# The last pair's second tile in another PSUM bank, and a new order of VectorE's work on pairs 1 to 3

**Profiler page.** How to read it: one execution, slowest core, us unless ns; L and a number is a source line. 1 busy time by engine, 2 the same in 40 slices (tenths; PEclk the granted TensorE clock), 3 DMA queues, 4 the chain that set the end, 5 groups by cost and what they waited for, 6 DMA issues and landing times.

```text
span 67.8 us, 1150 instructions; the slowest of 8 cores (66.7 to 67.8 us)
## 1 busy us (share of the span) xinstructions
PE 61.0 (90%) x377; PEld 51.1 (75%) x377; DVE 52.0 (77%) x153; ACT 37.6 (55%) x67; POOL 27.1 (40%) x33
## 2 busy tenths in 40 slices
PE   3996497999999999999999999999999999899900
PEld 1341496888889874599889787999999999799800
DVE  4437398899999958975586999598989999835950
ACT  0440359998857799696993296999165005320000
POOL 3104747740000029307193059379499440030400
PEclk9999999999999999999999999999999999999999
DMA  0596197899974000000000000000000000900045
GB/s 0 150 235 211 67 314 209 290 324 265 254 268 178 0 10 0 0 0 0 0 5 0 0 0 0 10 0 0 0 0 0 0 0 0 308 11 0 5 140 170
DMA packets 3014, 5.80 MB, mean 86 GB/s; under 512 B 432, under 2 KB 2480, under 8 KB 2880
## 3 DMA queue, kind: packets, MB, share of 16 engines
q1 hardware_dynamic: 2400, 5.13, 24.6%
q10 hardware_dynamic: 576, 0.52, 2.4%
q0 software_dynamic: 32, 0.07, 1.1%
HBM read 4.68 MB, written 1.05 MB: 84 GB/s over the span
## 4 chain that ended last, share of the span: by engine, by line
PE 64%; DVE 15%; DMA 6%; issue 4%; ACT 4%; POOL 2%; DVEq 1%; POOLq 0%; ACTq 0%
PE ps_bank L1029 13%; PE ps_bank L946 13%; PE ps_bank L990 6%; DMA x_sb<-x 6%; PE ps_bank L1118 5%; PE ps_bank L1010 4%; DVE x_sb L794 4%; PE ps_bank L1013 3%; PE ps_bank L1016 3%; PE ps_bank L960 3%; DVE u L815 3%; PE ps_bank L1043 2%; DVE x_sb L826 2%; PE ps_bank L978 2%; DVE z_stats L802 2%
## 5 line engine op out<-in xcount | busy, mean ns | idle before, releaser
L307 POOL TENSOR_TENSOR hm_lo<-hm,hm_hi 128x512 fp32r<-128x512 f32 (+1 forms) x10 | 13.7, 1382 | 9.4 <-ACT hm_hi L420 9.4
L946 PE MATMUL ps_bank<-w_hi,hm_hi 128*128 128x256 f32 x40 | 11.6, 294 | 0.2 <-ACT ps_bank L470 0.2
L1029 PE MATMUL ps_bank<-xm,w_sb 128*128 128x256 f32 x40 | 9.7, 383 | 0.0
L946 PE MATMUL ps_bank<-w_lo,hm_hi 128*128 128x256 f32 x32 | 9.0, 280 | 0.0
L946 PE MATMUL ps_bank<-w_hi,hm_lo 128*128 128x256 f32 x32 | 9.0, 280 | 0.0
L946 PEld LDWEIGHTS ps_bank<-w_hi,hm_hi 128*128 128x128 f32 x40 | 7.5, 188 | 0.8 <-issue 0.4
L1029 PEld LDWEIGHTS ps_bank<-xm,w_sb 128*128 128x128 f32 x40 | 7.1, 190 | 1.0 <-DVE xm L603 0.2
L665 DVE SCALAR_TENSOR_TENSOR hm<-chosen,late_sb,ps_bank 128x512 f32<-128x512 bf16 (+1 forms) x10 | 7.0, 740 | 1.1 <-ACT chosen L388 1.0
L990 PE MATMUL ps_bank<-xn 128*128 128x257 f32 (+1 forms) x32 | 6.2, 331 | 1.5 <-POOL xn L293 1.5
L990 PEld LDWEIGHTS ps_bank<-xn 128*128 128x128 f32 x32 | 5.3, 190 | 2.5 <-POOL xn L293 2.0
L312 POOL TENSOR_TENSOR w_lo<-w_sb,w_hi 128x256 fp32r<-128x256 f32 x4 | 2.8, 726 | 10.6 <-ACT w_last L408 10.6
(11 more groups left out here) (134 smaller groups left out, 145.8 us busy)
## 6 DMA issues: line engine op xcount, KB each, us to landing
w_sb<-w SPq DMA_DIRECT2D x2, 640.0 KB, 8.8
attn_w_sb<-attn_w SPq DMA_DIRECT2D x1, 1280.0 KB, 9.6
late_sb<-late SPq DMA_DIRECT2D x1, 896.0 KB, 12.1
out<-x_sb SPq DMA_DIRECT2D x3, 256.0 KB, 2.3
x_sb<-x ACTq DMA_DIRECT2D x4, 128.0 KB, 5.1
x_sb<-x SPq DMA_DIRECT2D x4, 128.0 KB, 4.8
out<-x_sb SPq DMA_DIRECT2D x2, 128.0 KB, 2.1
early_sb<-early POOLq DMA_DIRECT2D x1, 73.0 KB, 5.6
```

The lines of the kernel that those rows point to most:

```text
L307: nc.gpsimd.tensor_tensor(hm_lo[g][0:r, j, :], hm[0:r, j, :], hm_hi[g][0:r, j, :].bitcast(F32), ALU.subtract).then_inc(hm_lo_ready, 1)
L946: return mm(ps, lhs, rhs, start=False, stop=False, skip_group_check=True)
L1029: last = mm(ps_h[n][:, toks], w1_sb[:, c, chunk(j)], xm[:, c, GT * g + PT * first:GT * g + PT * (first + pairs)], start=(c == 0), stop=(c ...
```

**Old kernel.**

| | before |
|---|---|
| time, median of 2 runs | 69.79 us (69.2 to 70.39) |
| time of the profiled execution | 69.57 us |
| its span, slowest core | 67.8 us |
| TensorE matmul, busy | 61.0 us (90%) |
| VectorE, busy | 52.0 us (77%) |
| ScalarE, busy | 37.6 us (55%) |
| GpSimd, busy | 27.1 us (40%) |
| store of one tile, 128 KB, issue to landing | 2.1 us |
| store of one pair, 256 KB, issue to landing | 2.3 us |

**Task.**

```python
xn = layernorm(x)                       # over the features of each token
# path network: nine paths, one of them chosen for each token
x_mixed = mix(xn)                       # three taps along the tokens
h = einsum('bsd,pdm->bspm', x_mixed, W1) + b1
stacked_paths = einsum('bspm,pmd->bspd', h, W2) + b2
idx = argmax(tanh(x_mixed @ Wo1 + bo1) @ Wo2 + bo2)
collapsed = einsum('bspd,bsp->bsd', stacked_paths, one_hot(idx))
ffn = layernorm(xn + collapsed) * gamma + beta
# attention without softmax, a group norm over each head, an output projection
attn = groupnorm((q @ k.T) @ v) @ out_w.T + out_b
return x + attn + ffn
```

**Patch.** The second tile of pair 3 gets its path products in bank 4, whose last readers are the two that make attn_hi and attn_lo; the first tile stays in bank 1. The copy of pair 3's tokens becomes two copies, ahead of the residual copy of pair 2. Statistics and centring of pair 3 are done tile by tile (z_end), the variance of both tiles still in one operation for GpSimd. On VectorE pair 1's statistics and the finish of pair 0 go ahead of row_added(2), the finish of pair 1 ahead of row_added(3).

```diff
+        ps_ffn_end = bank[4]
...
+        def ffn_half(p, t):
+
+            ps = ps_ffn_end if (p, t) == (PAIRS - 1, 1) else ps_ffn[p]
+            return ps[:, D * t:D * (t + 1)]
...
+            def tokens_kept_end(t):
+
+                if t == 0:
+                    act.wait_ge(u_ready, PAIRS - 2)
+                else:
+                    act.wait_ge(attn_lo_ready, 1)
+                nc.scalar.activation(ffn_half(PAIRS - 1, t), xn[:, TILES - 2 + t, 0:D], ACT.Copy)\
+                    .then_inc(tokens_ready, 1)
...
             residual_kept(1)
             tokens_kept(2)
+            tokens_kept_end(0)
+            tokens_kept_end(1)
             residual_kept(2)
-            tokens_kept(3)
             residual_kept_end(0)
             residual_kept_end(1)
...
+            def z_end(t):
+
+                dve.wait_ge(ffn_ready, PAIRS + t)
+                at = TILES - 2 + t
+                link(nc.vector.bn_stats(z_stats[:, at, :], ffn_half(PAIRS - 1, t)))
+                link(nc.vector.bn_aggr(z_mv[:, at, :], z_stats[:, at, :]))
+                if t == 1:
+                    nc.vector.tensor_scalar(z_var[:, pair(PAIRS - 1)], z_mv[:, pair(PAIRS - 1), 1], EPS, None, ALU.add)\
+                        .then_inc(z_var_ready, 1)
+                dve.nop(nofuse=True)
+                last = nc.vector.scalar_tensor_tensor(u[:, at, :], ffn_half(PAIRS - 1, t), z_mv[:, at, 0:1], gamma,
+                                                      ALU.subtract, ALU.mult)
+                if t == 1:
+                    last.then_inc(u_ready, 1)
...
             row_added(1)
             matrix_low()
-            row_added(2)
-            row_added(3)
             z_statistics(1)
             z_moments(1)
             finish(0, 0)
             finish(0, 1)
+            row_added(2)
             finish(1, 0)
             finish(1, 1)
+            row_added(3)
             z_statistics(2)
             z_moments(2)
-            z_statistics(3)
-            z_moments(3)
+            z_end(0)
+            z_end(1)
             finish(2, 0)
...
-                    pe.wait_ge(tokens_ready, p + 1)
+                if t == 0 or p == PAIRS - 1:
+                    pe.wait_ge(tokens_ready, p + t + 1)
...
-                ps, hi, lo = ps_ffn[p][:, D * t:D * (t + 1)], hm_hi[g], hm_lo[g]
+                ps, hi, lo = ffn_half(p, t), hm_hi[g], hm_lo[g]
...
-                if t == 1:
+                if t == 1 or p == PAIRS - 1:
                     last.then_inc(ffn_ready, 1)
```

**Outcome.** Run time went down by 1.6%.

The kernel after the change takes 68.44 us (median of 11 runs, 68.18 to 68.69) against 69.64 us before (median of 10 runs, 69.20 to 70.39): ratio 0.9837, 95% interval 0.981 to 0.9864, so 1.2 us less. It is faster beyond its uncertainty, and by less than 2%.

What follows compares the result with a forecast made beforehand. From 58.00 us on it took TensorE, and behind it VectorE, to set the pace. The last finish 0.8 us earlier, stores about unchanged: 69.57 less 0.8 to 0.9 gives 68.7 us, between 68.0 and 69.5.

Steps and rivals of the forecast that it cites:

- The gap: Ahead of the last pair's path products: token copy some 3 us earlier, 0.38 us go, last matmul starts near 63.73, not 64.11.
- The tail: At the end on VectorE: one tile's statistics left, 1.2 us; last of four finishes ends near 64.45, 0.8 us earlier.
- The sum: Whole kernel: 69.57 us less 0.8 to 0.9 us gives 68.7 us.
- the stores' term: Behind the last finish: stores take 2.5 us of span, left as they are or a little less crowded.
- The way to slower: On VectorE: finishes and row additions stay at 1.3 us each, push the tail back over half a microsecond, 70.3 us.

**Why the prediction was right, and where its sum fell short.**

The main cause: in the last 14 us the kernel runs at TensorE's pace, and the change takes away what stood between TensorE and the end. TensorE lost 0.45 us at one gap (steps of 0.49 and 0.20 us between matmuls that became 0.12 us each, means over eight cores), and the last finish on VectorE ended 1.22 us after the start of the last matmul, now 0.80 us. In the chain of waits after the change, 118 matmuls run without a break for 13.85 us, and one finish of 0.48 us follows.

**The gap.** Predicted: TensorE's wait ahead of the last pair's products goes and 0.38 us with it, because the copy of that pair's tokens is done about 3 us earlier. The copy was done 3.2 us earlier and the wait went, but it had cost 0.45 us: besides the long step into the gap (0.49 us) the step behind the first matmul was long (0.20 us), which the prediction left out. For the late copy the prediction gave two reasons without taking them apart: the copy stood behind the residual copy in ScalarE's program, and VectorE, whose row additions stood ahead of pair 1's statistics, was late. Curing one is enough. With ScalarE's two copies swapped alone, and the row additions still at 2.61 us, the gap was gone and the kernel took 69.16 us, ratio 0.9931 (0.9897 to 0.9965). With VectorE's new order alone it was gone too, 69.19 us, ratio 0.9942 (0.9914 to 0.997). The second adds nothing that shows to the first: the whole change with VectorE's old order put back took 68.40 us, ratio 0.9846, against 0.9837 for the whole change. The copy in front, the residual copy, waited for pair 0's finish; what the token copy itself needs, the centred tiles u of pair 1, was ready at 55.92 us, in time for TensorE at 57.6.

**The tail.** Predicted: of the statistics one tile, 1.2 us, is left behind TensorE's path products, three finishes fit before TensorE is done, and the last one ends near 64.45. Measured: 1.24 us, and 64.48. The finishes begin at 62.64 and not at 62.4, as the first of them waits for TensorE's products for pair 2, but three still fit. The bank and the tile-by-tile statistics alone, with TensorE's long step kept at 0.56 us, gave 69.17 us, ratio 0.9949 (0.9919 to 0.998). VectorE is free at 62.5 where it was busy until 63.7, so the last finish waits for TensorE instead of for three other finishes. Why another bank goes with it: VectorE reads the first tile while TensorE writes the second. The bank and the split were not measured apart. The Trainium skill, page "PSUM — Partial Sum Buffer", section "PSUM bank collisions raise a hardware error", states that two engines must not be in one bank on the same partitions at once. No run here tried that.

**The sum.** The step that failed is the size of the stores' term. Predicted: 2.5 us from the last finish to the end, left as they are or a little less crowded, so 0.8 to 0.9 us in all; measured 1.20 us, from 69.64 to 68.44. The last finish came 0.84 us earlier, close to the 0.8 us predicted, but from there to the end it took 2.75 us before and 2.44 us after, means over eight cores: 0.31 us less. Of these, 0.14 us are shown to belong to the change: SyncE issues three stores one after the other, and an issue holds it for 0.35 to 0.47 us. When the finishes came every 0.4 us, the last store was issued 0.17 us behind its finish; now, with 0.57 us between the last two finishes, 0.03 us. That holds in each of the six kernels, the three in which the last pair's statistics are undivided and the three in which they are divided by tile. The Trainium skill, page "DMA: Bandwidth & Descriptors", section "Issuing engines are not separate DMA queues", says that issuing from several engines at once saves only the sequencer's time for the issue, usually small beside the transfer. The trace agrees on the sizes, with some 0.4 us for an issue and about 2 us to the landing of a tile; no run issued the last stores from several engines.

**What stays open.** The other 0.17 us lie between the issue of the last store and the end, 2.58 against 2.41 us; but three kernels with the divided statistics show 2.41 to 2.56 there and three without 2.45 to 2.58, in one execution each, so the 0.17 us are not shown to come from the change. Two cores make most of the difference: 3.01 and 3.09 us in the kernel before, where the other six took 2.36 to 2.49 us. The parts do add up. As a mean over all cores and executions the span fell by 0.52 us with the swap alone and by 0.54 us with the bank and the tiles alone; with the 0.07 us by which the gap was longer there (0.56 against 0.49 us) that makes 1.13 us, against 1.17 us for the whole change, each mean with a standard error of 0.03 to 0.05 us. So no interaction of the parts is shown.

**The way to slower.** It would have needed row additions that stay at 1.3 us each and push the tail back. They fell to 0.69 and 0.68 us, as GpSimd's last subtraction was over (53.02 us) before the first of them began (54.59 us), and VectorE then waited 1.32 us for pair 2's products, against 0.33 us before; even at 2.61 us for the two, in VectorE's old order, the tail was not pushed back.

**What to carry to other kernels.**

When a copy comes late, look at what stands in front of it in its own engine's program before blaming the engine that it names: a swap of two lines (69.16 us) gave all that a new order on another engine gave (69.19 us). Count a gap with the steps behind it, not by its idle time alone. At the end of a kernel, count what has to follow the last matmul; work for the first half of the data belongs under the matmuls of the second half, in a bank of its own, until one operation is left. And count the issues of the last stores as a line too: stores that became ready 0.39 us apart here, with issues of 0.37 and 0.47 us, waited for each other.

**What the runs showed of the hardware.**

VectorE's additions of the row (from pair 1 on) and GpSimd's last two subtractions in the kernel before, all with two operands in SBUF, in the order of their start:

```profile
49.84 0.68 DVE L794 TENSOR_TENSOR x_sb<-x_sb,attn_row 128x512 f32<-128x512 f32 x1
49.88 1.79 POOL L307 TENSOR_TENSOR hm_lo<-hm,hm_hi 128x512 fp32r<-128x512 f32 x1
51.32 0.90 DVE L794 TENSOR_TENSOR x_sb<-x_sb,attn_row 128x512 f32<-128x512 f32 x1
51.63 1.74 POOL L307 TENSOR_TENSOR hm_lo<-hm,hm_hi 128x512 fp32r<-128x512 f32 x1
52.15 1.77 DVE L794 TENSOR_TENSOR x_sb<-x_sb,attn_row 128x512 f32<-128x512 f32 x1
```

After the change GpSimd's last subtraction runs with no addition beside it:

```profile
51.73 1.29 POOL L313 TENSOR_TENSOR hm_lo<-hm,hm_hi 128x512 fp32r<-128x512 f32 x1
```

By itself an addition takes 0.68 or 0.69 us (the two last ones after the change, with GpSimd idle) and a subtraction 1.29 us. Where two overlap, the one that began later is drawn out: the addition at 49.84 kept its 0.68 us and the subtraction that began 0.04 us behind it took 1.79 us, while the two additions that began behind a subtraction both ended 0.55 us after that subtraction (52.22 against 51.67, 53.92 against 53.37). The Trainium skill, page "SBUF — State Buffer", section "Who interferes with whom", states that a VectorE instruction with two SBUF inputs contends with a GpSimd instruction that reads SBUF, and that the order of issue decides which of the two is blocked. The trace agrees, by these rows. For the two last additions it was worth 1.2 us of VectorE, 2.60 us against 1.37 us after the change, and nothing of the kernel's time, since VectorE then waited that much longer for TensorE (1.32 us against 0.33 us).

Behind a gap TensorE's second matmul began 0.19 to 0.20 us after the first, and 0.12 us where there was no gap, means over eight cores, in all six kernels.
